# Reordering the DRAM layouts of a two-layer convolution kernel, with Y stored in whole half planes

**Profile.** The page is one execution under the profiler, slowest core; times in us unless marked ns, Lnnn a source line. Parts: engine busy times, 40 slices in busy tenths (PEclk is TensorE's granted clock), DMA queues, the critical chain, the costliest instruction groups (busy, mean ns, idle before and its releaser), DMA issues.

```text
span 9995.8 us, 191789 instructions
## 1 busy us (share of the span) xinstructions
PE 8258.1 (83%) x68304; PEld 4608.4 (46%) x68304; DVE 5332.2 (53%) x7025; ACT 3765.6 (38%) x5412; POOL 3657.0 (37%) x2637
## 2 busy tenths in 40 slices
PE   1999999995587879788888879788888889788895
PEld 0444444442454545455454545454554545454441
DVE  2222222221476667566666667575666667575651
ACT  0110111110254445444444445444444545444440
POOL 2211222220244444444444444444444444444430
PEclk5999999997699999999999999899999999999995
DMA  9455555552257999999999999999999999999999
GB/s 84 68 101 101 96 87 88 88 94 51 51 145 183 239 230 250 230 240 236 237 236 233 240 231 247 232 239 229 238 242 230 239 234 246 233 239 232 235 287 226
DMA packets 1508589, 1916.01 MB, mean 192 GB/s; under 512 B 105408, under 2 KB 1155136, under 8 KB 1499392
## 3 DMA queue, kind: packets, MB, share of 16 engines
q1 hardware_dynamic: 1507712, 1904.62, 82.9%
HBM read 1130.35 MB, written 774.05 MB: 191 GB/s over the span
## 4 chain that ended last, share of the span: by engine, by line
issue 40%; POOL 24%; PE 5%; DMA 2%; DVE 2%; ACT 1%; SPq 1%; POOLq 0%; DVEq 0%; ACTq 0%
POOL gs L853 14%; POOL y L848 7%; POOL xn L842 3%; DMA yt<-Y 2%; PE dw L1164 2%; PE front L1123 1%; DVE cw L987 1%; SPq L757 1%; PE front L1133 1%; PE pd L1183 0%; DVE f L1016 0%; PE pd L1179 0%; DVE g L1038 0%; PE mid L1149 0%; DMA xin<-xs 0%
## 5 line engine op out<-in xcount | busy, mean ns | idle before, releaser
L1164 PE MATMUL dw<-ct,cw 128*128 128x363 f16 x18432 | 3292.1, 327 | 0.0
L853 POOL TENSOR_TENSOR gs<-g,gs 128x1090 f16<-128x1090 f32 x768 | 1822.9, 2374 | 2858.2 <-ACT gs L929 2858.2
L1164 PEld LDWEIGHTS dw<-ct,cw 128*128 128x128 f16 x18432 | 1704.9, 100 | 1384.2 <-issue 519.4
L554 PE MATMUL psC<-xn,c_Wc 128*128 (+1 forms) x9216 | 2042.0, 384 | 132.5 <-DVE img L493 88.9
L1038 DVE TENSOR_TENSOR g<-dw,g 128x363 f32<-128x363 f32 x2304 | 1200.6, 529 | 871.4 <-PE dw L1164 779.2
L923 ACT ACTIVATE g<-mid,c_w1g 128x363 f32<-128x363 f32 x2304 | 1175.2, 557 | 1171.5 <-PE mid L1149 1116.0
L848 POOL TENSOR_TENSOR y<-unfolded,y 128x512 f16<-128x512 f32 x768 | 1035.0, 1371 | 1252.6 <-ACT y L917 1252.6
L554 PEld LDWEIGHTS psC<-xn,c_Wc 128*128 128x128 f16 x9216 | 902.4, 98 | 1260.6 <-issue 132.5
L929 ACT ACTIVATE gs<-g 128x1090 f16<-128x1090 f32 x768 | 852.7, 1110 | 1352.0 <-DVE g L1038 1351.8
L987 DVE TENSOR_TENSOR cw<-c_tabs,c_cmask 128x1024 f16<-128x1024 f16 x768 | 1294.6, 1686 | 0.0
L1179 PE MATMUL pd<-yt,c_W 128*64 128x512 f16 x3072 | 530.8, 428 | 608.0 <-DMA yt<-Y 599.6
(11 more groups left out here) (98 smaller groups left out, 5576.5 us busy)
## 6 DMA issues: line engine op xcount, KB each, us to landing
Gd<-gs SPq DMA_DIRECT2D x768, 545.0 KB, 6.5
gt<-Gd SPq DMA_DIRECT2D x768, 545.0 KB, 9.2
ct<-Y SPq DMA_DIRECT2D x384, 562.0 KB, 9.3
Y<-y SPq DMA_DIRECT2D x192, 1056.0 KB, 16.8
yt<-Y SPq DMA_DIRECT2D x768, 264.0 KB, 9.1
img<-in_x SPq DMA_DIRECT2D x32, 2048.0 KB, 24.5
raw<-in_x SPq DMA_DIRECT2D x64, 1024.0 KB, 18.1
xs<-img SPq DMA_DIRECT2D x32, 2048.0 KB, 18.9
```

What stands on the lines that cost most here:

```text
L554: last = nc.tensor.matmul(psC[:, p, :], a["Wc"][:, wi, si * 4 + kw, :], view(xn[b][:], di * (RP + 2) * FR_W + (c * 4 + si) * FR_W + kw, [[ ...
L853: nc.gpsimd.tensor_tensor(gs[S % 3][:, 1], g[S % 2][:], gs[S % 3][:, 0], ALU.subtract).then_inc(glo, 1)
L1164: last = nc.tensor.matmul(dw[:, b, 0:NB], cw[S % 3][:, wi, q, :], view(ct[G % 3][:], s * Y1W + b * NB + (q // 2) * TP + q % 2, [[1, NB]]), ...
```

**Starting point.**

| quantity | before |
|---|---|
| time, median of 3 runs | 10016.69 us (lowest 10013.4) |
| profiled execution, its own time | 9997.92 us |
| its span in the trace | 9995.8 us |
| granted TensorE clock, mean | 0.915 |
| TensorE matmul busy | 8258.1 us (83%) |
| VectorE / ScalarE / GpSimd busy | 5332.2 / 3765.6 / 3657.0 us |
| DMA packets, bytes | 1508589, 1916.01 MB |
| packets under 512 B / under 2 KB / under 8 KB | 105408 / 1155136 / 1499392 |

**Computes.**

```python
# x: (16, 64, 128, 128) float32; gn: group norm over 32 groups
x = x + conv4x4(shifted_pad(gn(x)), W(gates))      # W is built from 45 small gates
v = conv1x1(gn(x), w_in)                           # 64 -> 192 channels
v = irfft2(rfft2(patches16x16(v)) * fft_w)
x1, x3, x5 = depthwise1x1(v), depthwise3x3(v), depthwise5x5(v)
g = gelu(x1)
x = x + conv1x1(concat([g * x3, g * x5, x1]), w_out)   # 576 -> 64 channels
```

**Modification.**

`xs` is stored by (image, half of the rows, channel), with 64 padding elements per row of 128 partitions, and its image rows are sorted by row modulo 4, so that the residual of one quarter is one run of 16 rows. `Gd` is ordered by third and position, so that one operand tile is one run. `Y1` is ordered by (image, 16-row half or position, group of 8 channels, part and row of 4 channels, plane). `Y1` is stored once per third instead of in two halves: eight transfers of whole half planes (528 elements) where there were four of quarter planes (264 elements); one semaphore `y_out` replaces two. The output is written in quarters and put in order on the host. Constants are permuted to the new order of the partitions.

```diff
-                    sp.dma_start(dram(xs, n * IM + par * HW, [[HW * HW, C], [2 * HW, RP], [1, HW]]),
-                                 view(img[b][:], 0, [[HW, RP], [1, HW]], C, C * par)).then_inc(img_out[b], 16)
+                    for h in range(2):
+                        for odd in range(2):
+                            sp.dma_start(dram(xs, n * XIM + h * C * XP + (2 * odd + par) * 16 * HW, [[XP, C], [HW, 16], [1, HW]]),
+                                         view(img[b][:], (32 * h + odd) * HW, [[2 * HW, 16], [1, HW]], C, C * par)).then_inc(img_out[b], 16)
...
             def x_load(n, qq):
...
-                for h in range(2):
-                    sp.dma_start(view(xin[:], 0, [[HW, 16], [1, HW]], C, C * h),
-                                 image_rows(a["xs"], n, h, 16 * qq, 16, 1)).then_inc(x_in, 16)
+                sp.dma_start(view(xin[:], 0, [[4 * HW, 4], [1, 4 * HW]]),
+                             dram(a["xs"], n * XIM + qq * 4 * HW, [[XP, P], [16 * HW, 4], [1, 4 * HW]])).then_inc(x_in, 16)
-            def y_store(n, k, half):
-                sp.wait_ge(ylo, filt_no(n, k + 1, 4 * half + 4))
+            def y_store(n, k):
+                sp.wait_ge(ylo, filt_no(n, k + 1, 8))
                 sp.sem_inc(issued, 1)
                 for h in range(2):
-                    sp.dma_start(dram(a["Y1"], (n % RING) * Y1N + k * C * Y1W + 1 + (16 * h + 8 * half + 1) * TP,
-                                      [[Y1W, C], [HID * Y1W, 32], [1, HALF // 2]]),
-                                 view(y[:], half * (HALF // 2), [[HALF, 32], [1, HALF // 2]], C, C * h)).then_inc(y_out[half], 16)
+                    for s in range(2):
+                        for part in range(2):
+                            sp.dma_start(dram(a["Y1"], (n % RING) * Y1N + k * 8 * Y1G + (2 * part + s) * Y1W + 1 + (16 * h + 1) * TP,
+                                              [[4 * Y1W, 32], [Y1P, 16], [1, HALF]]),
+                                         every_other(y[:], part * HALF, [[2 * HALF, 16], [1, HALF]], C * h + s)).then_inc(y_out, 16)
             def tiles(n, G):
...
-                sp.dma_start(ct[G % 3][:], dram(a["Y1"], (n % RING) * Y1N + G * 8 * Y1W,
-                                                [[HID * Y1W, 32], [2 * Y1W, 4], [1, 2 * Y1W]])).then_inc(c_in[G % 3], 16)
+                sp.dma_start(ct[G % 3][:], dram(a["Y1"], (n % RING) * Y1N + G * Y1G,
+                                                [[Y1P, 16], [2 * Y1W, 8], [1, 2 * Y1W]])).then_inc(c_in[G % 3], 16)
             def gates_store(n, S):
...
-                sp.dma_start(dram(a["Gd"], (n % RING) * GDN + (S // 2) * P * 4 * GW + (S % 2) * 2 * GW, [[4 * GW, P], [1, 2 * GW]]),
+                G = S // 2
+                sp.dma_start(dram(a["Gd"], (n % RING) * GDN + G // 8 * 16 * P * GDR + (G % 8 * 16 + S % 2) * GDR,
+                                  [[P * GDR, 16], [2 * GDR, 8], [1, GDR]]),
                              gs[S % 3][:]).then_inc(g_out[S % 3], 16)
             def operands(n, t):
...
-                sp.dma_start(gt[k][:], dram(a["Gd"], (n % RING) * GDN + k * P * 32 * GW + at * 32 * GW,
-                                            [[2 * GW, 16], [512 * GW, 8], [1, 2 * GW]])).then_inc(d_in[k], 16)
-                sp.dma_start(yt[k][:], dram(a["Y1"], (n % RING) * Y1N + at * 2 * HID * Y1W + k * C * Y1W + 1 + TP,
-                                            [[Y1W, C], [HID * Y1W, 2], [1, 32 * TP]])).then_inc(d_in[k], 16)
+                sp.dma_start(gt[k][:], dram(a["Gd"], (n % RING) * GDN + (k * 16 + at) * P * GDR,
+                                            [[8 * GDR, 16], [GDR, 8], [1, GDR]])).then_inc(d_in[k], 16)
+                sp.dma_start(yt[k][:], dram(a["Y1"], (n % RING) * Y1N + at * Y1P + k * 8 * Y1G + 1 + TP,
+                                            [[8 * Y1W, 16], [Y1W, 8], [1, 32 * TP]])).then_inc(d_in[k], 16)
             def residual_in(n, i):
...
-                for h in range(2):
-                    sp.dma_start(view(res[i % 2][:], 0, [[HW, 16], [1, HW]], C, C * h),
-                                 image_rows(a["xs"], n, h, i, 16, 4)).then_inc(r_in, 16)
+                sp.dma_start(res[i % 2][:].rearrange("p a b -> p (a b)"),
+                             dram(a["xs"], n * XIM + i * 16 * HW, [[XP, P], [1, 16 * HW]])).then_inc(r_in, 16)
             def residual_out(n, i):
...
-                for h in range(2):
-                    sp.dma_start(image_rows(a["out"], n, h, i, 16, 4),
-                                 view(res[i % 2][:], 0, [[HW, 16], [1, HW]], C, C * h)).then_inc(r_out, 16)
+                sp.dma_start(dram(a["out"], n * IM + i * P * 16 * HW, [[16 * HW, P], [1, 16 * HW]]),
+                             res[i % 2][:].rearrange("p a b -> p (a b)")).then_inc(r_out, 16)
             def body(n, proj, after):
...
-                        if h == 0 and sub == 1:
-                            if w == 0 and tr == 0:
-                                y_store(n, 1, 1)
-                            elif tr == 1 and F and has_front:
-                                y_store(fn, F - 1, 0)
-                            elif tr == 0 and w != 2 and (w == 1 or after):
-                                y_store(*((n, 2) if w == 1 else (n + 1, 0)), 1)
+                        if h == tr == 0 and sub == 1:
+                            if w < 2:
+                                y_store(n, w + 1)
+                            elif w == 3 and after:
+                                y_store(n + 1, 0)
...
             def unfold_high(n, F, s):
                 act.wait_ge(freed, slot_no(n, F, s) + 1)
-                until(act, y_out[s // 4], (n * KC + F - 1) * 32)
+                until(act, y_out, (n * KC + F - 1) * 128)
```

More of the change, by code:

```diff
@@ L51 @@
 STEP_AT = {at: t for t, at in enumerate((H, v) for H in range(1, 16) for v in ((0, 3, 5, 8) if H % 5 == 0 else (0, 5, 8)))}
-Y1N = HID * 32 * Y1W
+Y1G = 16 * Y1W
+Y1P = NG * Y1G
+Y1N = 16 * Y1P
+GDR = 2 * GW
+XP = 64 * HW + 64
+XIM = P * XP
 GDN = KC * P * 32 * GW
@@ L61, in view, with every_other @@
     return bass.AP(tensor=ap.tensor, offset=ap.offset + p0 * step + off, ap=[[step, n]] + [list(d) for d in dims])
+def every_other(ap, off, dims, p0):
+    step = ap.ap[0][0]
+    return bass.AP(tensor=ap.tensor, offset=ap.offset + p0 * step + off, ap=[[2 * step, C // 2]] + [list(d) for d in dims])
 def dram(ap, off, dims):
@@ L359, in prep @@
             def prep(n, b, m):
-                sp.wait_ge(img_out[b], OPEN + m * 32)
+                sp.wait_ge(img_out[b], OPEN + m * 128)
                 if not isinstance(n, int) or n:
@@ L382, in _ @@
             post(N - 1, 1)
-            sp.wait_ge(img_out[0], OPEN + 32 * (N // 2))
-            sp.wait_ge(img_out[1], OPEN + 32 * (N // 2))
+            sp.wait_ge(img_out[0], OPEN + 128 * (N // 2))
+            sp.wait_ge(img_out[1], OPEN + 128 * (N // 2))
         @block.gpsimd
@@ L630, in stage2 @@
         ylo = sem("y_lo")
-        y_out = [sem(f"y_stored{b}") for b in range(2)]
+        y_out = sem("y_stored")
         c_in = [sem(f"tiles_in{b}") for b in range(3)]
@@ L654, in until @@
                 eng.wait_ge(s, value)
-        def image_rows(ap, n, h, row, rows, step):
-            return dram(ap, n * IM + (64 * h + row) * HW, [[HW * HW, C], [step * HW, rows], [1, HW]])
         def patch(part, s):
@@ L715, in _ @@
             sp.wait_ge(zpad, 3)
-            sp.sem_inc(r_out, OPEN * 64)
+            sp.sem_inc(r_out, OPEN * 32)
             def x_load(n, qq):
@@ L720, in x_load @@
                 sp.sem_inc(issued, 1)
-                for h in range(2):
-                    sp.dma_start(view(xin[:], 0, [[HW, 16], [1, HW]], C, C * h),
-                                 image_rows(a["xs"], n, h, 16 * qq, 16, 1)).then_inc(x_in, 16)
-            def y_store(n, k, half):
-                sp.wait_ge(ylo, filt_no(n, k + 1, 4 * half + 4))
+                sp.dma_start(view(xin[:], 0, [[4 * HW, 4], [1, 4 * HW]]),
+                             dram(a["xs"], n * XIM + qq * 4 * HW, [[XP, P], [16 * HW, 4], [1, 4 * HW]])).then_inc(x_in, 16)
+            def y_store(n, k):
+                sp.wait_ge(ylo, filt_no(n, k + 1, 8))
                 sp.sem_inc(issued, 1)
                 for h in range(2):
-                    sp.dma_start(dram(a["Y1"], (n % RING) * Y1N + k * C * Y1W + 1 + (16 * h + 8 * half + 1) * TP,
-                                      [[Y1W, C], [HID * Y1W, 32], [1, HALF // 2]]),
-                                 view(y[:], half * (HALF // 2), [[HALF, 32], [1, HALF // 2]], C, C * h)).then_inc(y_out[half], 16)
+                    for s in range(2):
[3 more added lines that the diff above has]
+                                         every_other(y[:], part * HALF, [[2 * HALF, 16], [1, HALF]], C * h + s)).then_inc(y_out, 16)
             def tiles(n, G):
                 until(sp, cv, (n * NG + G - 2) * UNITS)
-                for half in range(2):
-                    sp.wait_ge(y_out[half], (n * KC + G // 8 + 1) * 32)
```

(51 more changed lines are left out.)

**Forecast.** Transfers, not TensorE, were taken to bound the second stage; 10,017 - 310 (packets) - 60 (DRAM order) + 120 (stall restarts) gave about 9,770 us, with 9,480 to 10,030 holding it 8 times in 10.

**Effect.** New time over old: 1.033, so slower.

| | before | after |
|---|---|---|
| time, median | 10024.29 us | 10353.74 us |
| ratio to before (95% interval) | 1 | 1.033 (1.0309 to 1.035) |
| profiled execution, its own time / span | 9997.92 / 9995.8 us | 10350.59 / 10348.5 us |
| granted TensorE clock, mean | 0.915 | 0.903 |
| DMA packets | 1508589 | 1092333 |

One of the four runs of the kernel before took 11151.87 us in a slower state; the median counts it, the ratio does not. The kernel became 3.3% slower, although it moves the same bytes in 28% fewer packets. Two stretches of the kernel after answer to the earlier trace rows; the columns are busy time and instructions of each engine, granted clock, DMA share and GB/s.

A forecast was written before the change was run, and what follows sets the result against it.

The forecast's parts named there:

- a restart of 4 us each: ScalarE's unfold waiting for the whole Y store: 30 stalls charged about 4 us each, 120 us added.
- The 17.0 us that it read for half a store: Y store in the second stage: a store of half the size was said to land in 17.0 us.
- 310 for packets: Whole second stage: lighter packets save some 310 us, from net 270 us in 5700.
- 60 for the order: Packets lying side by side in DRAM: another 60 us saved, called a guess.
- The forecast's way to slower: ScalarE's 30 stalls cost their full 25 us each, 750 against 310 saved, about 10,450 us; slower by over 2%: 0.14.
- The transfers set the pace: Second stage, from 3400 us: DMA share 0.97, TensorE busy 0.83, so transfers, not TensorE, were said to bound it.
- TensorE's 438.5 us wait for operands: Second stage: TensorE's direct operand wait, 438.5 us of 5700, taken as the cap on what lighter transfers can bring.
- Packets of 1056 B instead of 528 B for Y: Y, 162 MB in the second stage: 13,400 to 11,450 engine-us, saving 122 us of 16 engines.
- The larger packets of the residual: 206 residual transfers (108 MB) go to 8 KB packets: 9,200 to 6,550 engine-us, saving 165 us of 16 engines.
- The rate for 512 B packets: From the convolution stage (250 to 3200 us): 94 GB/s at share 0.50, so 43.6 ns per 512 B packet.

**Why the prediction was wrong.**

The forecast was 9770 us, faster; the kernel came out at 10353.74 us, slower by 3.3%.

**The cause.** Y is now stored once per third of the channels, and the store is released just before ScalarE unfolds the next third into the same SBUF tile `y`. In two of the four quarters of every image, 32 times in all, ScalarE waits for 4.3 MB to land, 27 us each time, 875 us in the trace, and the compute engines stand still with it. With nothing altered but a second SBUF tile for `y`, so that those unfolds need not wait, the kernel took 9912.7 us; its control with one tile took 10377.4 us (both with one table of taps, to make room). The wait is worth 465 us. The kernel before with only the whole store added took 1.0297 of its own time, so the loss does not need the new layouts.

**The step that failed.** The prediction saw these stalls and counted them rightly (30 forecast, 32 measured), but charged only a restart of 4 us each, 120 us, on the ground that the transfers work on through the store. (The 17.0 us that it read for half a store are those of one of the half's two transfers.) The restart was about that long: in the stall looked at, TensorE went on 4 us after ScalarE did. But the wait itself was not covered. There TensorE runs out of work some 5 us after the store is issued, and stands for 25 us; the DMA engines have only the store and three transfers behind it, and are at a share of 0.08 when it is over, because SyncE issues in order and its next item is a store of gates that were not made. Each stall cost 465 / 32 = 14.5 us net. That is less than 27 us, because TensorE waits less for the projection's operands: 133.6 us of 5700 with the stalls and 437.9 us without, 12.7 us for each of the 24 stalls in that stretch. The wait that the stall itself adds there, for the front's input, is 642.4 against 40.6 us, 25.1 us each; the two leave 12.4 us net, near the 14.5 measured.

**The second step.** For the layouts and larger packets 370 us were forecast (310 for packets, 60 for the order). Without the unfold's wait they brought 268 us with Y in halves (10207.6 to 9939.3) and 284 us with whole stores and two tiles (10197.1 to 9912.7). Those runs are from a chip on which the kernel before is 1.7 to 1.8% slower than in the first runs, from which the forecast was made. In the first runs the kernel after took 337 us more than the 10,017 that the sum starts from; if the wait costs 465 us there too, the layouts brought only some 130 us (an estimate, since no kernel without the wait ran there). Of the 584 us between forecast and outcome, some 345 are then the wait's and some 240 the layouts'. The forecast's way to slower, 10,450 us, had the right mechanism, and lay near the outcome partly by luck: its 750 us for the stalls and its 310 us saved were both too large.

**Mean DMA share taken for the limit.** "The transfers set the pace" was read from a share of 0.97, and TensorE's 438.5 us wait for operands was taken as what lighter transfers can win. With Y in halves, the new order of the gates took the share from 0.96 to 0.91, that wait from 498.0 to 421.8 us and the time from 10036 to 9939 us. A further fall of the share to 0.81 (whole stores, two tiles) left the wait at 437.9 us and the time at 9913 us, 0.3% away. So the time came down with the share from 0.96 to 0.91, and hardly from 0.91 to 0.81. What is left of the wait belongs to moments: in the trace of the kernel before, 433 of the 438.5 us end within 45 us of the start of a store of Y. The store is issued, then other transfers, some of which take 5 us to issue where 0.6 us is usual, and the operands come late. Its timeline shows it, SyncE first:

```profile
4022.69 4.70 SPq L729 DMA_DIRECT2D Y<-y  x2
4027.81 4.74 SPq L738 DMA_DIRECT2D ct<-Y  x1
...
4038.57 5.06 SPq L757 DMA_DIRECT2D gt<-Gd  x1
4043.83 0.56 SPq L759 DMA_DIRECT2D yt<-Y  x1
...
4314.20 4.15 SPq L729 DMA_DIRECT2D Y<-y  x2
...
4053.07 1.06 PE L1179 MATMUL pd<-yt,c_W 128*64 128x512 f16 x4 [16.80 <-DMA yt<-Y]
...
4336.75 1.07 PE L1179 MATMUL pd<-yt,c_W 128*64 128x512 f16 x4 [9.14 <-DMA yt<-Y]
```

The kernel with two tiles shows the same after a store of twice the size:

```profile
4038.05 16.50 SPq L740 DMA_DIRECT2D Y<-y  x8
...
4064.52 0.33 SPq L771 DMA_DIRECT2D yt<-Y  x1
...
4073.59 1.07 PE L1186 MATMUL pd<-yt,c_W 128*64 128x512 f16 x4 [21.83 <-DMA yt<-Y]
```

No run separates the store's part in this wait from that of the transfers between it and the operands. The Trainium skill, "DMA: Bandwidth & Descriptors", section "Queues, rings and completion order", says that each DMA engine consumes the descriptors of a ring in order. The trace of the kernel after agrees: an operand load (`yt`) issued behind the whole store took 10.9 us to land, where the median from 4000 to 9700 us is 6.2 us.

**The price of packets.** The terms were off more than their sum. Packets of 1056 B instead of 528 B for Y were to save 122 us of 16 engines in 5700; the share fell by 0.10, some 570 us of 16 engines, and next to nothing of time came of it. The order of the gates in DRAM alone, at equal packets, gave 97 us, more than the 60 us set down for all orders. The larger packets of the residual were to save 165 us of 16 engines, 0.03 of the share; with all new layouts but the gates' order, and Y in halves, the share was 0.96 at 235 GB/s against 0.97 at 238 GB/s before, the same engine time per byte, so no such saving can be seen (the two were not measured side by side). The rate for 512 B packets was also taken from too wide a stretch: the first layer's matmuls end at about 2379 us and not near 3200, and from 400 to 2200 us the trace reads 96 GB/s at a share of 0.57, which is 48.6 ns per 512 B packet and not 43.6.

**What stays open.** On the chip of the experiments the kernel before was 1.7 to 1.8% slower than in the first runs, while the kernel with one `y` tile and one table of taps took 10377 us there and the kernel after 10354 us in the first runs. So the change cost 3.3% in the first runs and, by that near twin, 1.8% in the experiments. There is no trace of the kernel before from the experiments, so whether the chip is the reason, which of its transfers is slower there, and how the gain of the layouts splits beyond the gates, was not settled. Nor do the parts add up there: the layouts alone gained 268 us, the whole store alone cost 310 us, and both together, by the twin, cost 180 us and not 42. The whole store is dearer in the new layouts, and why is open.

**What to carry to other kernels.**

Before two transfers are merged into one, look for who waits for the first of them: half of a store released half a stage earlier can hide completely, and the whole store at the stage's start stops whoever reuses its tile for as long as all its bytes take. Price such a wait at the time that the bytes take to land, less the work that the other engines have in hand and less the waits that end during the stall: here 27 us, less some 2 and some 12, which leaves 13 where 14.5 were measured. That the DMA engines are busy meanwhile covers nothing, if what comes next in the queue needs the stalled engines. A mean DMA share near 1 does not say how far time will follow it down: look at the waits on transfers one by one, and at what was issued just ahead of them.

**What was not expected of the hardware.**

Two orders of the same 4360 B packets in DRAM differ by 0.05 of DMA share (0.96 and 0.91) and by 97 us in a kernel of some 10000. Whole stores of Y in packets of 1056 B, against half stores in packets of 528 B, took 0.10 off the share at nearly the same GB/s (240 and 238); packet size and number of transfers changed together there. TensorE's granted clock stood at 0.50 during a pause of 25 us and was still there in the first stretch of work behind it, where 24 matmuls took 2.74 us instead of 1.50, so a stall goes on costing a little after it ends. And the kernel before, at a DMA share of 0.97 in its trace, took 10017 to 10024 us in the first runs and 10197 to 10208 us on the chip of the experiments; the kernel after and its twin with one table of taps, both at a share of 0.77, differ by only 0.2% between the two. They are not the same kernel, so this is a hint and no more.
